# Router weights padded to 128 columns, recurrent output kept in SBUF, gather buffers cleared in the routing stage

### What is the reference?

```python
x = norm(x + recurrent(x))        # 3 RG-LRU layers, then an RMS norm with norm_out_w
x = norm(x + moe_8_experts(x))    # each token to one expert (capacity 512 per expert, then argmax)
x = norm(x + attention(x))        # 16 heads, relative bias added after softmax, layer norm inside
x = norm(x + moe_16_experts(x))   # each token to the best 4 of 16 experts, weights renormalised
# both mixtures: logits = x @ Wg, softmax, choose; expert = gelu(x @ W1) @ W2
```

### Which lines change?

The recurrent output `H` is allocated outside and read by the join's transposes directly; the stage no longer stores it, and the join no longer loads it. Four of the join's eight input groups are loaded during the recurrent stage. The router's tile `WG` is 128 columns wide, cleared by GpSimd, and only its first E columns are loaded; each group's products fill a whole PSUM bank, two banks take turns, and VectorE copies the E columns of each token tile into `logits` group by group. This is done in attention too. The buffers `XG` are allocated beside routing, and GpSimd clears them there.

```diff
 def recurrent_layers(nc, xT, gate_w, cols, H, x, rows, rows_loaded):
-            hv = h_out.rearrange("(c p) (b s) -> p c b s", p=P, s=S)
-            for g in range(PAIRS):
-                sp.wait_ge(s_norm, DC * GB * ((LAYERS - 1) * PAIRS + g + 1))
-                for c in range(DC):
-                    sp.dma_start(hv[:, c, GB * g:GB * (g + 1)], H[:, c, GB * g:GB * (g + 1), PAD:]).then_inc(s_out, 16)
-            sp.wait_ge(s_out, 16 * DC * PAIRS)
+            for b in range(len(rows)):
+                sp.dma_start(rows[b][:], x.rearrange("(b j p) d -> p b j d", p=P, b=B)[:, b]).then_inc(rows_loaded, 16)
 def join(...):
-            WG = st.sb("WG", [P, DC, E])
-            L_ps = st.ps("L")
+            WG = st.sb("WG", [P, DC, P])
+            L_ps = [st.ps(f"L{k}") for k in range(2)]
...
-                    sp.dma_start(YT[q % 2][:], channels(yT, q)).then_inc(s_yt_in[q % 2], 16)
...
-                sp.dma_start(X[q % N][:], tokens(x, q)).then_inc(s_x[q % N], 16)
+                if q >= len(rows):
+                    sp.dma_start(X[q % N][:], tokens(x, q)).then_inc(s_x[q % N], 16)
...
-                sp.dma_start(WG[:], router.rearrange("(c p) e -> p c e", p=P)).then_inc(s_w, 16)
+                sp.wait_ge(s_wg, 1)
+                sp.dma_start(WG[:, :, 0:E], router.rearrange("(c p) e -> p c e", p=P)).then_inc(s_w, 16)
...
+                nc.gpsimd.memset(WG[:], 0.0).then_inc(s_wg, 1)
...
-                            mm = nc.tensor.transpose(y_ps[n % QT][:, at:at + P], YT[q % 2][:, c, j * P:(j + 1) * P], ident[:])
+                            mm = nc.tensor.transpose(y_ps[n % QT][:, at:at + P], h[:, c, q, PAD + j * P:PAD + (j + 1) * P], ident[:])
...
             def logit_products(q):
                 pe.wait_ge(s_zc, DC * (q + 1))
+                if q >= 2:
+                    pe.wait_ge(s_lc, q - 1)
                 for j in range(QT):
                     for c in range(DC):
-                        at = (QT * q + j) * E
-                        mm = nc.tensor.matmul(L_ps[:, at:at + E], ZT[q % 2][:, c, j * P:(j + 1) * P], WG[:, c],
+                        mm = nc.tensor.matmul(L_ps[q % 2][:, j * P:(j + 1) * P], ZT[q % 2][:, c, j * P:(j + 1) * P], WG[:, c],
                                               start=(c == 0), stop=(c == DC - 1))
...
+            def copy_logits(q):
+                dve.wait_ge(s_lg, q + 1)
+                nc.vector.tensor_copy(logits[:, QT * q:QT * (q + 1)],
+                                      L_ps[q % 2][:].rearrange("p (j e) -> p j e", j=QT)[:, :, 0:E]).then_inc(s_lc, 1)
...
+                if router is not None and 0 <= step - 6 < GROUPS:
+                    copy_logits(step - 6)
...
-                nc.vector.tensor_copy(logits[:].rearrange("p j e -> p (j e)"), L_ps[:, 0:TILES * E]).then_inc(s_dve, 1)
 def route(...):
             st.clear_old(pool)
+            for tile in XG:
+                nc.gpsimd.memset(tile[:], 0.0).then_inc(xg_zeroed, 1)
 def experts(...):
-            for r in range(R):
-                nc.gpsimd.memset(XG[r][:], 0.0).then_inc(s_zero, 1)
-            pool.wait_ge(s_zero, R)
+            pool.wait_ge(xg_zeroed, R)
             for n in range(R):
                 gather(n)
 def attention(...):
-        WG = st.sb("WG", [P, DC, E])
+        WG = st.sb("WG", [P, DC, P])
...
-        L_ps = s_ps[1][:, 0]
+        L_ps = [s_ps[1][:, k] for k in range(2)]
...
+                    k = (i - (TWO - LEAD)) * KC + slot
+                    if k >= 5 and k % 2 == 1 and (k - 5) // 2 < AHEAD_TILES:
+                        copy_logits((k - 5) // 2)
...
+            copy_logits(AHEAD_TILES)
+            copy_logits(AHEAD_TILES + 1)
             for j in range(KC):
                 z_statistics(B - 1, j)
             z_moments(B - 1)
             z_shift(B - 1)
-            dve.wait_ge(s_lg, B)
-            nc.vector.tensor_copy(logits[:].rearrange("p j e -> p (j e)"), L_ps[:, 0:TILES * E]).then_inc(s_dve, 1)
+            for b in range(AHEAD_TILES + 2, B):
+                copy_logits(b)
```

More of the change, by code:

```diff
@@ L91, with recurrent_layers @@
 XCS = 3
-def recurrent_layers(nc, xT, gate_w, cols, h_out):
+def recurrent_layers(nc, xT, gate_w, cols, H, x, rows, rows_loaded):
     with ExitStack() as ctx:
         st = Stage(nc, ctx, "rec")
-        H = st.sb("H", [P, DC, B, PAD + S])
         W = st.sb("W", [P, LAYERS, 3, DC, D])
@@ L144, in recurrent_layers @@
         s_dve = st.sem("dve_chain")
-        s_out = st.sem("stored")
         block = ctx.enter_context(nc.Block())
@@ L432, with join @@
 AHEAD = 2
-def join(nc, tag, x, ys, outs, ident, *, yT=None, rms_w=None, affine=None, plus=None, outT=None, router=None, logits=None,
+def join(nc, tag, x, ys, outs, ident, *, h=None, rows=(), rows_loaded=None, rms_w=None, affine=None, plus=None, outT=None, router=None, logits=None,
          bufs=GROUPS, scaled_on_act=True):
@@ L447, in join @@
         st = Stage(nc, ctx, tag)
-        X = [st.sb(f"X{k}", [P, QT, D]) for k in range(N)]
+        X = list(rows) + [st.sb(f"X{k}", [P, QT, D]) for k in range(len(rows), N)]
         Y = [st.sb(f"Y{k}", [P, QT, D]) for k in range(N)]
@@ L462, in join @@
         if rms_w is not None:
-            YT = [st.sb(f"YT{k}", [P, DC, QT * P]) for k in range(2)]
             junk = st.sb("junk", [P, D])
@@ L471, in join @@
             E = router.shape[1]
-            WG = st.sb("WG", [P, DC, E])
-            L_ps = st.ps("L")
+            WG = st.sb("WG", [P, DC, P])
+            L_ps = [st.ps(f"L{k}") for k in range(2)]
         s_x = [st.sem(f"x_loaded{k}") for k in range(N)]
-        s_yt_in = [st.sem(f"yT_loaded{k}") for k in range(2)]
         s_w = st.sem("weights_loaded")
@@ L494, in join @@
         s_lg = st.sem("logits_product")
+        s_lc = st.sem("logits_copied")
+        s_wg = st.sem("router_cleared")
         s_st = [st.sem(f"z_stored{k}") for k in range(N)]
@@ L510, in load @@
             def load(q):
-                if rms_w is not None:
-                    if q >= 2:
-                        sp.wait_ge(s_yt, QT // 2 * (q - 1))
-                    sp.dma_start(YT[q % 2][:], channels(yT, q)).then_inc(s_yt_in[q % 2], 16)
                 if q >= N:
@@ L561, in _ @@
                 nc.gpsimd.memset(eps[:, k:k + 1], value).then_inc(s_eps, 1)
+            if router is not None:
+                nc.gpsimd.memset(WG[:], 0.0).then_inc(s_wg, 1)
             st.clear_old(pool)
@@ L566, in y_transposes @@
             def y_transposes(q):
-                pe.wait_ge(s_yt_in[q % 2], 16 * (q // 2 + 1))
                 for pair in range(QT // 2):
@@ L714, in add @@
                 k = q % N
-                dve.wait_ge(s_x[k], loads * (q // N + 1))
+                if q >= len(rows):
+                    dve.wait_ge(s_x[k], loads * (q // N + 1))
+                elif q == 0:
+                    dve.wait_ge(rows_loaded, 16 * len(rows))
                 if q >= N:
@@ L760, in normalise @@
                                             ALU.subtract, ALU.mult).then_inc(s_z, 1)
-            for step in range(0 if scaled_on_act else GROUPS + 3):
+            def copy_logits(q):
+                dve.wait_ge(s_lg, q + 1)
+                nc.vector.tensor_copy(logits[:, QT * q:QT * (q + 1)],
+                                      L_ps[q % 2][:].rearrange("p (j e) -> p j e", j=QT)[:, :, 0:E]).then_inc(s_lc, 1)
+            for step in range(0 if scaled_on_act else GROUPS + 6):
                 if 0 <= step - 1 < GROUPS:
@@ L766, in _ @@
                     normalise(step - 2)
-                if plus is not None and step >= 3:
+                if plus is not None and 0 <= step - 3 < GROUPS:
                     next_residual(step - 3)
+                if router is not None and 0 <= step - 6 < GROUPS:
+                    copy_logits(step - 6)
             for t in range(-AHEAD, GROUPS + AHEAD if scaled_on_act else -AHEAD):
@@ L780, in _ @@
                     next_residual(t - 2)
-            if router is not None:
-                dve.wait_ge(s_lg, GROUPS)
-                nc.vector.tensor_copy(logits[:].rearrange("p j e -> p (j e)"), L_ps[:, 0:TILES * E]).then_inc(s_dve, 1)
 def identity(nc, ident, s_zero):
@@ L832, with route @@
 BITS = 30
-def route(nc, tag, E, K, C, logits, bias, comb_out, TOK, TE, background=(), zeroed=()):
+def route(nc, tag, E, K, C, logits, bias, comb_out, TOK, TE, XG, xg_zeroed, background=(), zeroed=()):
     NT = slot_tiles(E, K)
@@ L1180, in wait, with experts @@
         eng.wait_ge(sem, value)
-def experts(nc, tag, E, K, xe, TOK, TE, W1, W2, w_loaded, ident, outs, biases=None):
+def experts(nc, tag, E, K, xe, TOK, TE, XG, xg_zeroed, W1, W2, w_loaded, ident, outs, biases=None):
     NT = slot_tiles(E, K)
-    R = 2 * SLOTS_AT_ONCE
+    R = len(XG)
     with ExitStack() as ctx:
         st = Stage(nc, ctx, tag)
-        XG = [st.sb(f"XG{r}", [P, D + E]) for r in range(R)]
         XT = [st.sb(f"XT{r}", [P, DC, P]) for r in range(2)]
@@ L1203, in experts @@
         y_ps = [st.ps(f"y_ps{r}", (P, D)) for r in range(2)]
```

(35 more changed lines are left out.)

### What does the profiler show before the change?

How to read it: one execution, slowest core, us unless ns; L and a number is a source line. 1 busy time by engine, 2 the same in 40 slices (tenths; PEclk the granted TensorE clock), 3 DMA queues, 4 the chain that set the end, 5 groups by cost and what they waited for, 6 DMA issues and landing times. The chain is left out here.

```text
span 2075.4 us, 33422 instructions
## 1 busy us (share of the span) xinstructions
PE 1697.8 (82%) x9958; PEld 1155.9 (56%) x9959; DVE 1203.9 (58%) x1926; ACT 1086.7 (52%) x2285; POOL 614.9 (30%) x560
## 2 busy tenths in 40 slices
PE   4988898482299969899999999942599999999990
PEld 1333333282199836443444444441499999999990
DVE  6999998386611155357999999258433333333334
ACT  5777776440033324127788888612355555555554
POOL 0000000000156422211222222100377777777760
PEclk9999999755599979988999999855699999999995
DMA  3000001354022096603333333066244444444427
GB/s 127 1 0 0 0 0 41 102 185 162 9 67 64 29 308 226 132 3 71 76 96 96 96 96 91 22 219 232 72 66 73 69 68 69 68 67 69 70 22 243
DMA packets 150376, 182.07 MB, mean 88 GB/s; under 512 B 29683, under 2 KB 110974, under 8 KB 150144
## 3 DMA queue, kind: packets, MB, share of 16 engines
q1 hardware_dynamic: 108512, 136.68, 21.6%
q0 software_dynamic: 33536, 43.71, 12.3%
q10 hardware_dynamic: 8224, 0.39, 0.2%
HBM read 115.96 MB, written 70.65 MB: 90 GB/s over the span
## 5 line engine op out<-in xcount | busy, mean ns | idle before, releaser
L1284 PEld LDWEIGHTS f_ht_ps<-f_XT,f_WS 128*128 128x128 f32 x2944 | 359.9, 194 | 15.9 <-DVE f_WS L1377 2.7
L1284 PE MATMUL f_ht_ps<-f_XT,f_WS 128*128 128x128 f32 x2944 | 363.4, 277 | 3.2 <-ACT f_XT L1325 1.4
L1292 PE MATMUL f_y_ps<-W,f_HT 128*128 x1472 | 347.9, 379 | 0.0
L2099 DVE TENSOR_REDUCE att_MX<-att_s_ps 128x2 f32<-128x1024 f32 x256 | 305.8, 1217 | 68.3 <-PE att_s_ps L1856 68.1
L1248 POOL DMA_INDIRECT moe<-f_Y,TOK x184 | 278.3, 1512 | 183.1 <-ACT f_Y L1350 145.6
L2062 ACT ACTIVATE att_PT<-att_st_ps 128x512 f32<-128x512 f32 x512 | 278.8, 595 | 77.5 <-PE att_st_ps L1881 69.7
L1292 PEld LDWEIGHTS f_y_ps<-W,f_HT 128*128 128x128 f32 x1472 | 265.5, 190 | 28.6
L1377 DVE COPY f_WS<-W 128x1024 f32 x184 | 135.0, 735 | 212.0 <-issue 109.1
L303 PE MATMUL rec_gate<-rec_XC,rec_W 128*128 128x512 f32 x384 | 188.7, 645 | 68.9 <-ACT rec_R L205 42.8
L1881 PE MATMUL att_st_ps<-att_Q,att_K 50*128 50x512 f32 x512 | 223.1, 491 | 19.4 <-ACT att_PT L2062 19.0
L1385 DVE TENSOR_TENSOR f_Y<-f_y_ps,f_B 128x256 f32<-128x256 f32 x144 | 61.2, 425 | 296.4 <-PE f_y_ps L1292 296.4
(11 more groups left out here) (262 smaller groups left out, 2280.8 us busy)
## 6 DMA issues: line engine op xcount, KB each, us to landing
W<-in_w SPq DMA_DIRECT2D x48, 512.0 KB, 10.0
att_Q<-qk_pairs SPq DMA_DIRECT2D x192, 64.0 KB, 2.9
att_K<-qk_pairs SPq DMA_DIRECT2D x192, 64.0 KB, 3.0
qk_pairs<-prj_HI SPq DMA_DIRECT2D x16, 512.0 KB, 3.8
qk_pairs<-prj_LO SPq DMA_DIRECT2D x16, 512.0 KB, 5.1
rec_H<-in_xT SPq DMA_DIRECT2D x8, 512.0 KB, 7.8
recurrent_T<-rec_H SPq DMA_DIRECT2D x8, 512.0 KB, 3.3
n_YT<-recurrent_T SPq DMA_DIRECT2D x8, 512.0 KB, 3.9
```

The costliest lines, as they stand in the source:

```text
L1284: mm = nc.tensor.matmul(ht_ps[r % 2][:, f * P:(f + 1) * P], WS[r % 2][:, at:at + P], XT[r % 2][:, c], start=(c == 0), stop=(c == DC - 1))
L1292: mm = nc.tensor.matmul(y_ps[r % 2][:], HT[r % 2][:, f], W2[:, bass.ds(e * W_EXPERT + f * D, D)], start=(f == 0), stop=(f == FC - 1))
L2099: nc.vector.tensor_reduce(MX[n % 2][:, qc, :, p], s_ps[m % 2][:], AX.X, ALU.max).then_inc(s_mx, 1)
```

### How fast was the old version?

| | |
|---|---|
| median of 3 runs | 2076.93 us (2070.39 to 2079.27) |
| profiled execution | 2077.11 us, span 2075.4 us |
| TensorE / VectorE / ScalarE / GpSimd busy | 82% / 58% / 52% / 30% |
| granted clock, mean | 0.883 of full speed |
| granted clock, 40 equal slices in tenths | 9999999755599999988999999855699999999995 |
| first join | 401 to 474 us; VectorE's last normalise ends at 461.3, the logits are copied at 473.7 |
| first routing, then experts | 474 to 561 us, experts from 561 us |
| attention's tail | last piece of heads about 1342 us, logits copied at 1372.7 |

### Faster or slower?

The kernel now needs 1.2% less time.

The changed kernel took 2053.17 us (median of 5, 2048.16 to 2055.20) against 2076.93 us: ratio 0.9884, 95% interval 0.9864 to 0.9905, 24 us less. Timed again beside another kernel it gave 0.9879 (0.9863 to 0.9895). The forecast was 2047 us, within 2037 to 2061.

What follows compares the result with a forecast made beforehand. The prediction took the kernel as bound by stages following one another on one core, so time saved at four joints is saved at the end: 8 + 6 + 9 + 7 = 30 us, giving 2047 us, likely 2037 to 2061.

Steps and rivals of the forecast that it cites:

- The join begins 8 us earlier: First joint: with the recurrent output kept in SBUF, TensorE starts the join at 401 instead of 409.0 us, gaining 8 us.
- Padding lets the clock rise: Router products in join and attention: 128 columns let TensorE's clock rise from half, costing a few tenths of a microsecond per group.
- The window that the prediction read: Inside the first join, 430 to 450 us: TensorE busy throughout at half clock, 1.2 GHz, VectorE busy 19.65 of 20 us.
- The join's logits come 6 us sooner: End of the first join: VectorE sets the pace and the logits' 12 us trail shrinks to about 6, gaining 6 us.
- The sum: All four joints: join start 8, join logits 6, attention's tail 9 and two gathers 7 us, together 30 us, giving 2047.
- the bad case: Half clock stays; padding costs 0.5 us in some 14 groups, waits stall VectorE 1.6 per group: about 2080 us; slower 0.02.
- Attention's tail gains 9 us: End of attention: at full clock, ScalarE and VectorE's chain to the last normalised tile bounds it, gaining 9 us.
- 7 us for the two gathers: Heads of both expert stages: clearing gather buffers during routing saves 4 us in the first, about as much in the second.

### Why was the prediction right, and where its terms were off?

**The outcome.** The kernel got 24 us faster, where 30 were forecast, for two reasons of about equal net size. First, keeping the recurrent output in SBUF, with half of the join's input loaded ahead, and clearing the gather buffers early: with the router left as it was, these alone took the kernel from 2078.09 to 2065.11 us, 13 us. Second, the router's products padded to 128 columns, with which TensorE's granted clock is 1.00 instead of 0.50 where the logits end a stage: the changed kernel with the products cut back to 8 and 16 columns took 2075.42 us, ratio 0.9998 to the kernel before, against 0.9884 with the padding, so the padding is worth 22 us by the medians and 24 by the ratios. But the second bank and the group-by-group copies that come with it cost 10 to 13 us with narrow products (2075.42 us with them, 2065.11 without; 12.7 by the ratios), so the router's rework brings 11 to 12 net. What they cost beside padded products was not measured.

**"The join begins 8 us earlier": right.** From the last recurrent result to the first transposes 12.7 us became 3.9. With the store put back alone it was 8.0: the store held 4.2 us of it, and the stretch with the loads ahead of the router's weights the other 4.6.

**"Padding lets the clock rise": right at the end of the stages.** Before, TensorE was busy in all of the join's last 13.5 us and the clock stayed at 0.50, 1.2 GHz; its last thirty-two products took 6.83 us. With 128 columns the clock there was 1.00 and the last thirty-two took 3.74 us. In the last 20 us of attention it was 1.00 instead of 0.50, and with narrow products again 0.57. The window that the prediction read, 430 to 450 us, does not show the padding's worth. It went from 0.50 to 0.74, but with narrow products and the recurrent output in SBUF it was 0.65 and 0.67, and VectorE sets the pace there: at 0.67 and with the old router the join still took 65.1 us. Nor is the clock steady in the join: after a pause the next products run at half clock (3.75 us for sixteen) and then at full clock (1.95 us). The Trainium skill ("TensorE: Matmul & The Clock Gate", "What's actually happening") says that the gate follows how busy the array has been lately. This trace agrees only in part: at the end of the join before, an engine shown busy throughout stayed at 1.2 GHz.

**"The join's logits come 6 us sooner": this step failed.** From the first transposes to the last logits the join went from 65.1 to 64.2 us. The sum took the new order of copies as free once the clock rises, and priced its wait only as the bad case. The wait holds at either clock: the third group's products wait for VectorE's copy of the first group's logits, which stands several groups later in VectorE's order, and the fifth group's for the copy of the third's, and TensorE rests 4.4 us before each in the changed kernel. The last group's transposes stand behind the first of these; VectorE waits 1.2 us for ScalarE and ends its last normalise 1.6 us later after the first transposes (53.9 us instead of 52.3). After that, three groups of products and most of a fourth remain instead of three. With narrow products this makes the join 70.0 us instead of 65.1. The padding takes 5.8 us off that, to 64.2, so the trail of the logits behind VectorE shrank from 12.9 to 10.3 us and not to 6.

**"Attention's tail gains 9 us": the mechanism right, the size too large.** From the last transposes of the sums to the last logits copied 30.5 us became 23.2, and 24.8 in a second profile: 6 to 7 us. As forecast, TensorE now rests there until ScalarE has normalised the last tile (1.80 us). With narrow products and early copies the same stretch was 29.5, so most of the gain is the padding's. The rest of the padding's worth in attention lies before that, where narrow products with early copies took 41 to 42 us from the last maxima copy to the last transposes of the sums, against 33 to 37 with padding and 35 to 38 with the old router. Whether the early copies or chance keep the clock down there was not settled.

**"7 us for the two gathers": half right.** The first expert stage gave 3.4 us (7.9 to 4.5 from the token table to the first transposes). The second gave 0.6, and 0.3 in a second profile: the gather started 3.3 us sooner after its table, but 0.5 us behind the 2 MB broadcast of the output biases, which takes 7.4 us to land, and its rows came 7.3 us after its start instead of 4.5. Before, while the buffers were cleared, that load had been under way for 3.8 us. With the biases loaded in routing the stretch was 4.9 us instead of 8.6. The gain was lost to a collision of transfers that the clearing had kept smaller. The Trainium skill ("DMA: Bandwidth & Descriptors", "Queues, rings and completion order") says that each DMA engine takes turns between its queues packet by packet; the late landing beside the broadcast, 7.3 us against 3.5 without it, is in keeping with that.

**What chance adds.** The terms that the sum named, as seen in the profiles, add up to about 20 us instead of 30 (8.8 + 0.9 + 7.3 + 3.4 + 0.6 = 21 with the first profile's tail, 19.4 with the second's). Some 3 us more in the first pair of profiles come from a stretch of attention that the change doesn't touch, and two profiles of the changed kernel differ there by 4 us: with TensorE busy in all of 924 to 930 us in both, the clock was 0.89 in one and 0.50 in the other. So the forecast lies 6 us from the result, inside its range, with two terms nearly empty: the join's logits gave 1 us of 6 and the second gather at most 0.6 of about 3. The join's start, the first gather and the tail carried it, and the profiles leave a few of the 24 us without a cause.

**The bad case** named in the prediction was a clock that stays low with waits on copies, 2080 us. The nearest thing measured is the kernel with the columns cut back: 2075.4 us. It comes near partly by chance. The products of that kernel are not padded, and the wait cost VectorE 1.6 us in the whole join, not 1.6 us per group. Nor does the bad case's own sum close: 7 us of padded products and 1.6 us in each of 14 groups would end at about 2091; 2080 needs the stall in seven of them.

### What carries over to other kernels?

Before counting a busy TensorE as the limit, look at the clock column beside it: an engine busy with narrow products at half clock may be helped by wider, emptier ones. Look also at who sets the pace in that stretch: where VectorE did, a clock of 0.67 instead of 0.50 bought nothing. When a buffer is given a second copy, find where the copy that frees it stands in its engine's order, not only how long it takes; here copies of 0.2 us cost 5 us of a stage, with narrow products. And when a transfer is made to start earlier, look at what else starts then.

### What did the runs show of the hardware?

Sixteen 8-column products at half clock took 3.42 us, nearly as long as the same products 128 columns wide (3.62 to 3.75 us), while at full clock the 128-column ones took 1.95 us: here the empty columns cost 0.2 to 0.3 us per sixteen, and at the end of the join and of attention the clock was full with them and half, or near it, without. The rows of a gather of 128 rows were used 3.1 us after its start with no other load beside it, 7.3 us beside a broadcast of 2 MB, and 3.5 us in the same place with the broadcast moved away.
